# Graph attention on one core: denominators by one bfloat16 product of three weight parts, banks opened by the first tile's product

### What does this kernel compute?

```python
relevant = segment_sum(x[src] * edge_weight[:, None], dst)              # layer one
x = layernorm(x + relevant @ W1 + (relevant * x) @ W2)

q, k, v = (x @ Wq + bq), (x @ Wk + bk), (x @ Wv + bv)                   # layer two, 8 heads
e = edge_attr @ We + be
logits = ((q[dst] * k[src]).sum(-1) + (q[dst] * e).sum(-1)) * SCALE
m = segment_max(logits, dst)
ex = exp(logits - m[dst])
attn = ex / segment_sum(ex, dst)[dst]
x = layernorm(x + segment_sum(attn[..., None] * v[src], dst) @ Wo + bo)
```

### What does the change do?

Half 1 of a bank is computed with bfloat16 operands. The float32 weight is split in three bfloat16 parts whose sum is the weight: the first is the weight rounded (ScalarE), VectorE subtracts it, ScalarE rounds the rest, and VectorE subtracts again. The three parts of eight heads are 24 columns of one product a tile; the other operand is the upper half-word of each float32 of `put`. The three parts stay in 24 rows of `acc`, and the last stage, which turns rows of `acc` into denominators, sums them with `row_head`. The first tile's product in a half now has the start flag and the opening products fall away (once, at the very first bank, they stay). The bank's first column is multiplied by 0 or 1, `begun`, before the addition; `begun` says whether the tile's first edge has the node of the edge before it. The loads of the words change with it, and `rel` is loaded by one transfer in place of two. Several semaphores are merged.

```diff
                 def load_rel(n):
...
-                    for h in range(2):
-                        sp.dma_start(rel[h * ED:(h + 1) * ED, i, :], rel_flat[bass.ds(n.g * AP, AP)].rearrange(
-                            "(a e) -> a e", a=1).to_broadcast([ED, AP])).then_inc(rel_in[i], 16)
+                    sp.dma_start(rel[:, i, :], rel_flat[bass.ds(n.g * AP, AP)].rearrange(
+                        "(a e) -> a e", a=1).to_broadcast([P, AP])).then_inc(rel_in[i], 16)
...
                     sp.dma_start(neg_rel[:, i, :], neg_cols[:, tiles]).then_inc(words_in[i], 16)
-                    sp.dma_start(window[:, i, :], firsts[tiles].rearrange("(a t) -> a t", a=1)).then_inc(words_in[i], 16)
-                    sp.dma_start(shift[:, i, :], offs[tiles].rearrange("(a t) -> a t", a=1)).then_inc(words_in[i], 16)
+                    sp.dma_start(window[:, i, :, :], spans[:, tiles].rearrange("(a w) t -> a w t", a=1)).then_inc(words_in[i], 16)
+                    sp.dma_start(begun[:, i, :], joint[tiles].rearrange("(a t) -> a t", a=1).to_broadcast([P, A])
+                                 ).then_inc(words_in[i], 16)
...
                 def gather_ends(n):
-                    wait(pe, weight_ready, n.plus(-1).count())
+                    wait(pe, third_part, n.plus(-1).count(2))
...
                 def out_bank(c, k):
...
-                    for i in range(2):
-                        if k == 0 and not c.is_from(1):
-                            nc.tensor.matmul(out_ps[:, 1 - i, :].rearrange("p (s e) -> p s e", e=P), blank[:],
+                    if k == 0 and not c.is_from(1):
+                        for i in range(2):
+                            nc.tensor.matmul(out_ps[:, i, :].rearrange("p (s e) -> p s e", e=P), blank[:],
                                              blank[:].rearrange("p (a e) -> p a e", a=1).to_broadcast([P, S, P]),
                                              start=True, stop=True)
-                        else:
-                            nc.tensor.matmul(out_ps[:, 1 - i, 0:1], blank[:], blank[:, 0:1], start=True, stop=True)
-                        nc.tensor.matmul(out_ps[:, 1 - i, bass.ds(past, 1)], blank[:], blank[:, 0:1],
-                                         start=False, stop=True, skip_group_check=True)
                     pe.wait_ge(msg_ready[k], c.count())
                     pe.wait_ge(put_ready[k], c.count())
                     msg = messages_of(c, k)
-                    columns = [slice(0, P)] + [bass.ds(at, P) for at in later]
                     for s in range(S):
-                        lanes = slice(s * Q + k * H, s * Q + (k + 1) * H)
-                        nc.tensor.matmul(out_ps[0:H, 1, columns[s]], weight[:, c.slot, lanes],
-                                         put[:, k % 2, s, :], start=False, stop=True, skip_group_check=True)
+                        nc.tensor.matmul(out_ps[:, 0, columns[s]], msg[:, s, :], put[:, k % 2, s, :],
+                                         start=(s == 0), stop=True, skip_group_check=True)
+                    if k == 0:
+                        pe.wait_ge(third_ready, c.count())
+                    ones = put[:, k % 2].bitcast(BF16).rearrange("p s (e w) -> p s e w", w=2)[:, :, :, 1]
                     for s in range(S):
-                        mm = nc.tensor.matmul(out_ps[:, 0, columns[s]], msg[:, s, :], put[:, k % 2, s, :],
-                                              start=False, stop=True, skip_group_check=True)
+                        mm = nc.tensor.matmul(out_ps[0:3 * H, 1, columns[s]],
+                                              third[:, s * B + k].rearrange("p w h -> p (w h)"), ones[:, s, :],
+                                              start=(s == 0), stop=True, skip_group_check=True)
                     mm.then_inc(out_done[k], 1)
...
+                def rest_of(c):
+                    dve.wait_ge(third_part, c.count(2, 1))
+                    wait(dve, third_ready, c.plus(-1).count())
+                    nc.vector.tensor_tensor(rest[:].rearrange("p (t h) -> p t h", h=H),
+                                            weight[:, c.slot, :].rearrange("p (t h) -> p t h", h=H),
+                                            third[:, :, 0, :], ALU.subtract).then_inc(rest_ready, 1)
+
+                def last_part(c):
+                    dve.wait_ge(third_part, c.count(2))
+                    nc.vector.tensor_tensor(third[:, :, 2, :], rest[:].rearrange("p (t h) -> p t h", h=H),
+                                            third[:, :, 1, :], ALU.subtract).then_inc(third_ready, 1)
...
                     column = acc[:, :, bass.ds(first, 1)]
-                    nc.vector.tensor_tensor(column, column, out_ps[:, :, 0:1], ALU.add).then_inc(joined, 1)
-                    nc.vector.tensor_copy(acc[:, 1, bass.ds(first + 1, SP - 1)], out_ps[:, 1, 1:SP]
+                    nc.vector.scalar_tensor_tensor(out=column, in0=column, scalar=begun[:, c.slot, k * S:k * S + 1],
+                                                   in1=out_ps[:, :, 0:1], op0=ALU.mult, op1=ALU.add).then_inc(joined, 1)
+                    nc.vector.tensor_copy(acc[0:3 * H, 1, bass.ds(first + 1, SP - 1)], out_ps[0:3 * H, 1, 1:SP]
                                           ).then_inc(den_kept[k], 1)
...
                     if mid:
                         messages(n, 0)
+                        rest_of(n)
                     if new:
                         picks(m, 2)
+                    if mid:
+                        last_part(n)
+                    if new:
                         products(m, 0)
...
+                def first_part(n):
+                    wait(act, out_done[B - 1], n.plus(-1).count())
+                    nc.scalar.activation(third[:, :, 0, :], weight_ps.rearrange("p (t h) -> p t h", h=H), ACT.Copy
+                                         ).then_inc(third_part, 1)
+
+                def second_part(n):
+                    act.wait_ge(rest_ready, n.count())
+                    nc.scalar.activation(third[:, :, 1, :], rest[:].rearrange("p (t h) -> p t h", h=H), ACT.Copy
+                                         ).then_inc(third_part, 1)
...
                         exponents(n)
                         weight_copy(n)
+                        first_part(n)
                     if new:
                         q_drain(m, 1)
+                    if mid:
+                        second_part(n)
...
-                    heads = den_lane[:].rearrange("l (h a) -> l a h", a=DH)[:, 0, :]
                     for j in range(4):
-                        mm = nc.tensor.matmul(den_ps[:, j, :], lanes[:, j, :], heads, start=True, stop=True)
+                        mm = nc.tensor.matmul(den_ps[:, j, :], lanes[:, j, :], row_head[:], start=True, stop=True)
```

More of the change, by code:

```diff
@@ L198, in prepare @@
         neg_first = sb("neg_first", [P, TP])
+        joint_t = sb("joint_t", [P, NC, 1])
         mark_t = sb("mark_t", [P, 4, NC, P])
@@ L260, in _ @@
                                  ).then_inc(prep_stored, 16)
-                sp.wait_ge(prep_stored, 16 * (10 + ZC * REPLICAS + 3))
+                sp.wait_ge(prep_stored, 16 * (10 + ZC * REPLICAS + 4))
             @block.vector
@@ L481, in _ @@
                 body(Step(0, 0, 2))
-                act.wait_ge(offs_ready, 2)
-                act.dma_start(e["offs"].rearrange("(p q j) -> p q j", q=8, j=4), off_q[:]).then_inc(offs_stored, 16)
+                act.wait_ge(offs_ready, 1)
+                act.dma_start(e["spans"][1].rearrange("(p q j) -> p q j", q=8, j=4), off_q[:]).then_inc(offs_stored, 16)
                 body(Step(0, 1, 2))
@@ L865, in attention_and_out, with attention @@
         acc = sb("acc", [P, 2, N + NB])
-        den_lane = sb("den_lane", [P, P])
+        row_head = sb("row_head", [P, H])
         head_of_t = sb("head_of_t", [H, P])
-        attention(nc, e, acc, den_lane, head_of_t)
-        nodes_two(nc, e, acc, den_lane, head_of_t)
-def attention(nc, e, acc, den_lane, head_of_t):
+        attention(nc, e, acc, row_head, head_of_t)
+        nodes_two(nc, e, acc, row_head, head_of_t)
+def attention(nc, e, acc, row_head, head_of_t):
     N, D, H, DH, ED = e["N"], e["D"], e["H"], e["DH"], e["ED"]
@@ L909, in attention @@
         q_start = sb("q_start", [1, 3, A], I32)
-        window = sb("at_window", [1, 3, A], I32)
-        shift = sb("at_shift", [1, 3, A], I32)
+        window = sb("at_window", [1, 3, 2, A], I32)
+        begun = sb("at_begun", [P, 3, A])
         kv = sb("kv", [P, 6, U, 2 * D])
@@ L934, in attention @@
         weight = sb("weight", [P, 3, P])
+        rest = below
+        third = sb("third", [P, A, 3, H], BF16)
         ke_ps = [ctx.enter_context(nc.psum_tensor(f"ke_ps{i}", [P, S, P], F32)) for i in range(2)]
@@ L966, in attention @@
             "swept_done", "ends_ready", "carry_ready", "inflow_ready"))
+        third_part, rest_ready, third_ready = (sem(n) for n in ("third_part", "rest_ready", "third_ready"))
```

(74 more changed lines are left out.)

38 lines of the change are left out of this document (15 added, 23 removed).

### What does the profiler show before the change?

How to read it: one execution, slowest core, us unless ns; L and a number is a source line. 1 busy time by engine, 2 the same in 40 slices (tenths; PEclk the granted TensorE clock), 3 DMA queues, 4 the chain that set the end, 5 groups by cost and what they waited for, 6 DMA issues and landing times. The chain is left out here.

```text
span 11513.0 us, 230901 instructions
## 1 busy us (share of the span) xinstructions
PE 7420.9 (64%) x51824; PEld 6066.1 (53%) x51824; DVE 4901.4 (43%) x18944; ACT 3697.3 (32%) x8640; POOL 8286.6 (72%) x6569
## 2 busy tenths in 40 slices
PE   2444444444444444444444799999999999999998
PEld 1343443433434333344343577777777777777776
DVE  2333333333333333333334655555555555555554
ACT  1111111111111111111111355555555555555554
POOL 2888888888888888888885566666666666666661
PEclk7666666666666666666667899999999999999997
DMA  9666666666666666666666777777777777777772
GB/s 212 105 106 106 106 106 106 106 106 105 106 106 106 106 106 106 106 105 106 106 105 158 207 190 188 187 189 188 188 188 188 188 188 188 188 188 188 188 188 75
DMA packets 2237267, 1663.39 MB, mean 144 GB/s; under 512 B 734324, under 2 KB 1995062, under 8 KB 2236630
## 3 DMA queue, kind: packets, MB, share of 16 engines
q0 software_dynamic: 628992, 668.10, 35.3%
q1 hardware_dynamic: 1602018, 962.01, 30.5%
q10 hardware_dynamic: 5877, 29.94, 0.7%
HBM read 1374.52 MB, written 284.53 MB: 144 GB/s over the span
## 5 line engine op out<-in xcount | busy, mean ns | idle before, releaser
L499 POOL DMA_INDIRECT rel_sum<-sums,row x3224 | 5003.1, 1552 | 1192.3 <-issue 647.9
L1130 POOL DMA_INDIRECT kv<-kv_rows,src_idx x3232 | 3205.1, 992 | 1603.9 <-issue 930.3
L450 PE MATMUL coef_ps<-same,spread 128*128 128x128 f32 x6448 | 1632.1, 437 | 3531.1 <-DVE spread L415 2969.6
L450 PEld LDWEIGHTS coef_ps<-same,spread 128*128 128x128 f32 x6448 | 1421.7, 325 | 3707.3 <-DVE spread L415 3126.0
L429 DVE TENSOR_TENSOR row<-moved,src_col 128x8 int32<-128x8 f32 x403 | 69.3, 172 | 3781.2 <-DMA rel_sum<-sums,row 3781.2
L478 ACT ACTIVATE sums<-sum_ps 128x512 f32<-128x512 f32 x806 | 437.7, 595 | 2888.4 <-DMA rel_sum<-sums,row 2886.2
L415 DVE TENSOR_SCALAR spread<-iota_n,rel_col,w_col 128x128 f32<-128x128 f32 x3224 | 1215.9, 382 | 0.0
L472 ACT ACTIVATE coef<-coef_ps 128x512 f32<-128x512 f32 x806 | 481.3, 597 | 2282.4 <-PE coef_ps L450 2282.4
L411 DVE SCALAR_TENSOR_TENSOR same<-src_bc,src_col,later 128x128 f32<-128x128 f32 x3224 | 1119.4, 347 | 180.3 <-DVE row L429 165.9
L1465 ACT ACTIVATE put<-iota_n,at_neg_rel 128x128 f32<-128x128 f32 x3232 | 1026.7, 393 | 242.3 <-PE out_ps L1239 242.3
L1239 PE MATMUL out_ps<-put,kv 128*128 128x128 f32 x6464 | 1030.8, 307 | 0.0
(11 more groups left out here) (180 smaller groups left out, 8316.5 us busy)
## 6 DMA issues: line engine op xcount, KB each, us to landing
q_win<-q_rows SPq DMA_DIRECT2D x3232, 64.0 KB
src_bc<-src_flat SPq DMA_DIRECT2D x403, 512.0 KB, 4.2
x_win<-in_x SPq DMA_DIRECT2D x3224, 64.0 KB
rel<-rel_flat SPq DMA_DIRECT2D x404, 256.0 KB
attr<-in_edge_attr SPq DMA_DIRECT2D x804, 128.0 KB
kv<-kv_rows,src_idx POOLq DMA_INDIRECT x3232
mark<-marks SPq DMA_DIRECT2D x808, 64.0 KB
rel_sum<-sums,row POOLq DMA_INDIRECT x3224, 3.4
```

What stands on the lines that cost most here:

```text
L450: last = nc.tensor.matmul(coef_ps[k][:, i, :], spread[:, b, j, :], same[:, b, j, :], start=True, stop=True)
L499: pool.indirect_dma_start(out=rel_sum[r], out_offset=bass.IndirectOffsetOnAxis(ap=row[:, b, j:j + 1], axis=0), in_=sums[:, b, j, :], in_of ...
L1130: pool.indirect_dma_start(out=kv[:, 2 * i + u, j, :], out_offset=None, in_=kv_rows, in_offset=bass.IndirectOffsetOnAxis(ap=src_idx[:, i, t ...
```

### How fast was the old version?

| what | value |
|---|---|
| time, median of 3 | 11517.56 us (11513.58 to 11517.6) |
| profiled execution, its own time | 11514.62 us |
| its span | 11513.0 us |
| TensorE, matmul busy | 7420.9 us (64%) |
| VectorE busy | 4901.4 us (43%) |
| ScalarE busy | 3697.3 us (32%) |
| GpSimd busy | 8286.6 us (72%) |

### What did the forecast say?

TensorE sets the attention stage's pace, with GpSimd's gathers the next limit at 20.5 us a group; falling from 23.9 to 20.9 us over 202 groups saves 606 us, giving 10,910 us, within 10,730 to 11,090.

### Faster or slower?

Run time went down by 2.9%.

| kernel | time, median | ratio to before, 95% interval |
|---|---|---|
| before | 11517.62 us (11513.58 to 11524.38) | 1 |
| changed | 11183.22 us (11176.81 to 11187.33) | 0.9709 [0.9698, 0.9719] |

The account below looks back on a forecast made before the run.

Parts of the forecast that it names:

- TensorE sets the pace, and the bfloat16 products give time back: Attention stage: TensorE, busy 93.8%, sets the pace; four bfloat16 products at 0.24 to 0.48 us a bank replace 0.97 us.
- The openings of a bank are worth 0.18 us each time, 0.7 us a group: Each bank on TensorE: removing its four opening products was to save the 0.18 us they take.
- The granted clock stays as it was: TensorE, attention stage: 2.9 to 3.8 us a group given back at the mean clock, granted at 0.93 before.
- the strongest way to the other side: TensorE: new waits lower the clock every group; with 128 more broadcast writes, period 24.1 us, total 11,560 us; no chance given.
- GpSimd is the next limit at 20.5 us: Attention stage: gathers take 15.9 us a group plus 4.6 us of issue gaps, so the period can hardly fall below 20.5.
- The added work on ScalarE and VectorE is harmless: Two copies and two subtractions, under 1.2 us a group together, on engines little over half busy, behind 3 us of TensorE work.

### Why was the prediction wrong?

The direction was right and so was the first step, that TensorE holds the stage and that the bfloat16 products give it time back; the size was not: 334 us against about 610. The forecast had TensorE give back 2.9 to 3.8 us in a group of 23.9 us. It gave back 1.71 us. Main cause of what was measured: the denominators' products became shorter, from 0.97 to 0.33 us a bank, which is 2.56 us a group, and 0.85 us of that were lost again, on balance, most of it by the estimate below to a TensorE that now runs at its lower clock level in every group; what the removed openings gave back, longer idle time took. That left a group of 22.2 us. Right beside it lay a second limit that the forecast had not looked for, the 22.0 us that the SyncE queue needs to issue a group's transfers. What the prediction took for the next limit, the gathers with 20.5 us, lay behind both.

- **TensorE sets the pace, and the bfloat16 products give time back: right.** The prediction allowed 0.24 to 0.48 us for a bank's four products; they take 0.33 us, 82 ns each. The Trainium skill's page "TensorE: Matmul & The Clock Gate", section "Back-to-back issue gap", gives about 81 ns a product for a stream of weight loads and products of 128 columns; the trace agrees. A run with the bfloat16 products and the old openings took 11157.5 us, so this part alone carries all of the gain.
- **The openings of a bank are worth 0.18 us each time, 0.7 us a group: this step failed.** The timeline of before has about 0.18 us at banks 0 and 1, but 0.37 us at banks 2 and 3, so the term was read too small; what came back for it was nothing. With the openings removed and the float32 products kept, the kernel took 11520.7 us, a ratio of 1.0001 [0.9991, 1.0010]. Around the last bank of a group the openings stood in time that TensorE's sequencer needed anyhow: it reads column offsets into registers and checks four waits there, after it has been held up by the product of the drop. Before, the bank's first weighted product came 1.18 us after the drop product with the openings between them; without the openings it comes 1.35 us after it, with idle time in their place. With the register load and the waits moved ahead of the drop it was 0.74 us. Which of the two, load or waits, takes how much of it wasn't tried, nor why the time without the openings is longer than with them. With the float32 products kept, banks 0 to 2 gained 0.65 us a group by the openings' removal, and the stretches around the last bank lost 0.66 us.
- **The granted clock stays as it was: this step failed.** The forecast named as the strongest way to the other side that the granted clock falls in every group and not in about every second. That is what happened, at a smaller price than that case assumed (22.2 us a group, not 24.1). Before, 56 of 133 groups took about 22.6 us with no stretch at the lower level; of 143 groups of the changed kernel none did. In the timeline of the changed kernel, over the 6 us that follow the first product of the last bank, the granted clock is 0.52, close to the lower of its two levels, 1.2 GHz of 2.4, and eight products take 2.08 us in place of 1.16. Ahead of it TensorE idles 1.18, 0.26 and 0.63 us. With products that nothing reads in the first and the last of these idle stretches, 0.95 was granted in place of 0.89. The price is an estimate from the stretches: from the last bank to the next edge turn a group takes 6.63 us and 4.54 us at the full clock (2.41 and 2.13, the shortest in the run with the register load ahead), so 2.1 us go to the clock; before, the same sum is 6.61 against 5.35 at best, 1.3 us. By this the clock takes about 0.8 us a group more than it did. No run filled the idle time with the queue relieved as well, so this price is not measured in the kernel's time. The Trainium skill's "TensorE: Matmul & The Clock Gate", section "A second HAM failure mode: psum-queue depth-cycling", tells of small idle times between groups of products that let the clock go back and forth; the trace agrees, and the run with the filled idle times bears it out.
- **GpSimd is the next limit at 20.5 us: this step failed, and alone it would have kept the kernel from the forecast.** It was taken from the busiest engine on the page. The page does not count the issuing of transfers as busy time, and so SyncE, which issues 31 transfers a group, does not appear among the engines at all. The view of its queue's waits shows it: 1.6 us of waiting in a group of 23.9 us before the change, so a need of 22.3 us. The change itself brings that need only to 22.0 us, so no more than 1.9 us a group was to be had without relief there, whatever TensorE gave back. Three different kernels stopped at 22.0 us a group: the bfloat16 products with the old openings (11157.5 us), the register load ahead (11142.2 us) and the filled idle time (11144.3 us), each with TensorE waiting, up to 3.1 or 3.2 us at a time, for query rows that SyncE had issued but that had not landed yet.
- **Two limits side by side: shown by the square of four runs.** The changed kernel takes 11183.2 us; with only the register load ahead 11142.2; with only three loads moved from SyncE's to ScalarE's queue 11187.2; with both 10930.9. Each alone is worth 41 us or nothing, the two together 252 us. With both, the group takes 20.9 us, which is the forecast's number, but not by its limit, so that the number comes out there is in part luck: the gathers fill 20.5 us of the group, yet TensorE waited for one of them 0.3 us in 2000 us. The 20.9 us are for the most part a mean of groups of 19.6 us at the full clock (78 of 152) and of 22.3 us with a stretch at the lower one (66). That the gathers would hold the group if the clock did not fall is likely, since 19.6 us is less than the 20.5 us they need; no run shows it.
- **The added work on ScalarE and VectorE is harmless: right.** The two rounding copies take 273 and 309 ns, the two subtractions 285 and 292 ns, 1.16 us a group in all (the forecast was under 1.2). From 8000 to 10000 us of the changed kernel TensorE waits for none of them.

The Trainium skill's page "DMA: Bandwidth & Descriptors", section "Issuing engines are not separate DMA queues", says that issuing on several engines saves only the sequencer's time, "which is usually small relative to the DMA itself". In this kernel that time was a limit, right behind TensorE's own: 22.0 us of issues and gaps in a group of 22.2 us, while the 16 DMA engines were busy 73% of the window.

### What carries over to other kernels?

Before time is taken off the engine that holds a stage, work out for every other one what it needs in a period: the period less its waits, and that also for the queues that issue transfers, which show no busy time. The gain ends at the largest of these needs, and two limits that lie within 1% of each other hide each other: undoing one shows little or nothing, so try the pair. An engine that is nearly full holds the stage only if somebody waits for it: look for that wait before a limit is called reached. Small products that stand between a wait and the next bank may cost nothing where they are, as here, where the sequencer was at work around them; where they are removed, try to move the register loads and the waits behind them ahead of the wait as well.

### What did the runs show of the hardware that was not expected?

- In the changed kernel a group of 31 issues on SyncE costs 16.1 us of issuing (with the short gaps between issues of a kind) and 5.9 us of gaps. A load of eight query windows takes 4.0 us to issue, 0.5 us each; the change's single transfer in place of two for `rel` takes 0.35 us in place of 1.18, but the load of `at_window`, now two rows with a stride, takes 0.70 us in place of 0.29.
- In every third group (the loop of SyncE holds three), the gap ahead of the first edge load was 2.5 to 3.8 us in place of about 0.3, before and after the change and also in the run in which the queue waited for nothing (mean of all groups 1.24 us). With the three loads gone from SyncE's loop it was at most 0.71 us and 0.44 us on average. These 0.8 us are nearly all of the difference between the 3.0 us a group that were freed and the 2.1 us that were worked out ahead; what the gap is was not tried.
- Adding about 1.5 us of useless products (1.0 us in the wait for the carry, 0.5 us after the drop) to each group made the changed kernel 39 us faster; the granted clock was 0.95 in place of 0.89.
